# A Mamba2 block with two MLPs: the state decays sent through memory, the causal mask written by ScalarE, and another order in the chunk loop

**Profile.** One profiled execution on the slowest core, in us unless ns is written; L12 is line 12 of the kernel. 1 busy time (PEld: TensorE's weight loads), 2 busy tenths in 40 slices (PEclk: granted clock), 3 DMA queues, 4 the chain that ended last, 5 costly groups with the idle time before them and its releaser, 6 DMA issues.

```text
span 540.7 us, 8831 instructions
## 1 busy us (share of the span) xinstructions
PE 527.1 (97%) x3278; PEld 462.4 (86%) x3278; DVE 446.3 (83%) x664; ACT 331.1 (61%) x522; POOL 90.3 (17%) x138
## 2 busy tenths in 40 slices
PE   7998999999999999999999999999999999999995
PEld 6885677777778999999999999999999988999983
DVE  4995879877778989879887898889978999978765
ACT  6787757654745656555667655566576665576642
POOL 5305322574300000000050000000500000140003
PEclk9999999999999999999999999999999999999998
DMA  8545522100301433222233322223333224322602
GB/s 269 172 145 195 175 79 98 61 0 1 136 21 68 167 118 113 82 84 82 110 118 116 118 80 80 82 113 118 116 118 102 84 69 158 108 61 106 213 2 78
DMA packets 14298, 56.96 MB, mean 105 GB/s; under 512 B 1840, under 2 KB 1840, under 8 KB 11184
## 3 DMA queue, kind: packets, MB, share of 16 engines
q1 hardware_dynamic: 14256, 56.40, 30.1%
HBM read 51.67 MB, written 4.72 MB: 104 GB/s over the span
## 4 chain that ended last, share of the span: by engine, by line
PE 91%; DVE 3%; issue 2%; DMA 1%; POOL 1%; ACT 1%; SPq 0%; POOLq 0%; DVEq 0%; ACTq 0%
PE bank L519 28%; PE bank L521 28%; PE bank L520 27%; PE bank L526 2%; PE bank L635 1%; PE bank L639 1%; PE bank L625 1%; PE bank L645 1%; DMA resid<-in_x 1%; PE bank L621 1%; DMA pair_raw<-in_pairs 1%; PE bank L615 1%; DVE xbc L1315 0%; DVE att L1368 0%; DVE bn L1652 0%
## 5 line engine op out<-in xcount | busy, mean ns | idle before, releaser
L519 PE MATMUL bank<-t_hi,pair_hi 128*128 128x256 f32 x276 | 78.1, 283 | 1.6 <-issue 0.9
L521 PE MATMUL bank<-t_hi,pair_lo 128*128 128x256 f32 x276 | 77.4, 281 | 0.0
L520 PE MATMUL bank<-t_lo,pair_hi 128*128 128x256 f32 x276 | 77.3, 280 | 0.0
L519 PE MATMUL bank<-down_hi,g_hl 128*128 128x512 f32 x196 | 76.8, 392 | 0.1
L521 PE MATMUL bank<-down_hi,g_hl 128*128 128x512 f32 x196 | 76.7, 391 | 0.0
L520 PE MATMUL bank<-down_lo,g_hl 128*128 128x512 f32 x196 | 76.6, 391 | 0.0
L519 PE MATMUL bank<-act_hi,pair_hi 128*128 128x512 f32 (+1 forms) x204 | 73.0, 358 | 0.1
L521 PE MATMUL bank<-act_hi,pair_lo 128*128 128x512 f32 (+1 forms) x204 | 69.7, 342 | 0.0
L520 PE MATMUL bank<-act_lo,pair_hi 128*128 128x512 f32 (+1 forms) x204 | 69.5, 341 | 0.0
L1029 ACT ACTIVATE down_hi<-down_raw 128x1024 fp32r<-128x1024 f32 (+1 forms) x23 | 24.0, 1042 | 70.8 <-PE bank L521 70.8
L1516 DVE TENSOR_TENSOR pair_lo<-pair_raw,pair_hi 128x1024 fp32r<-128x1024 f32 x48 | 58.4, 1218 | 0.0
(11 more groups left out here) (201 smaller groups left out, 1329.5 us busy)
## 6 DMA issues: line engine op xcount, KB each, us to landing
raw<-in_units SPq DMA_DIRECT2D x24, 1024.0 KB, 4.7
down_raw<-in_downs SPq DMA_DIRECT2D x22, 512.0 KB, 3.3
pair_raw<-in_pairs SPq DMA_DIRECT2D x14, 512.0 KB, 4.5
pair_rests<-pair_lo SPq DMA_DIRECT2D x5, 512.0 KB, 5.1
pair_lo<-pair_rests SPq DMA_DIRECT2D x5, 512.0 KB, 3.3
resid<-in_x SPq DMA_DIRECT2D x8, 256.0 KB, 5.3
down_raw<-in_firsts_w SPq DMA_DIRECT2D x8, 256.0 KB, 3.1
out<-resid SPq DMA_DIRECT2D x8, 256.0 KB, 3.0
```

Of the source, the lines that this page charges most:

```text
L519: pe.matmul(dst, w_hi, m_hi, start=start, stop=False, skip_group_check=shared)
L520: pe.matmul(dst, w_hi, m_lo, start=False, stop=False, skip_group_check=shared)
L521: return pe.matmul(dst, w_lo, m_hi, start=False, stop=stop, skip_group_check=shared)
```

**Starting point.**

| what | before |
|---|---|
| median of 3 runs | 542.33 us |
| the profiled execution | 542.38 us |
| its span, first to last instruction | 540.7 us |
| granted TensorE clock, mean | 0.996 |
| TensorE (PE) busy | 527.1 us, 97% |
| VectorE (DVE) busy | 446.3 us, 83% |
| ScalarE (ACT) busy | 331.1 us, 61% |
| GpSimd (POOL) busy | 90.3 us, 17% |
| chain that ended last | PE 91%, DVE 3%, issue 2% |

**Reference program.**

```python
a = dt * A                                  # one decay exponent per token and head
cs = cumsum(a, over the tokens of a chunk)
Ldec = where(tri, exp(cs[q] - cs[k]), 0)    # the "decay" tile, 128 x 128 per head
att = einsum('qn,kn->qk', C, B) * Ldec
Yd = att @ (x * dt)                         # inside the chunk
dec_end = exp(cs[-1] - cs)                  # "to_end"
states = einsum(dec_end, B, x * dt)
g = exp(cs[-1])
S_next = g * S + states                     # the state handed to the next chunk
Yo = einsum(C, S, exp(cs))                  # "carry" holds exp(cs), ce = C * carry
y = (Yd + Yo + D * x) * silu(z)
h = res + y @ w_out.T                       # then rmsnorm and the MLP
```

**Modification.** The two matmuls with `ones` and the one with `never` go, in every chunk. In their place:

- `running_sums(half)`: two short matmuls per half make the running sums of 4 chunks and 4 heads at once, on 16 partitions of B_E. ScalarE takes one exponential (`from_start`) and stores it in a scratch tensor in memory; `load_carry(n)` reads a chunk's 2 KB back, spread to all 128 partitions, into a `carry` that is now double. The second call stands at it = 2, behind `scores(3)`.
- `mask(n)`: ScalarE writes the mask into B_D ahead of the `strict` matmuls, which add to it. One matmul before the first, `bank_set`, opens the bank.
- Chunk 0 has no earlier state: its `ce` and its decayed state are left out, and the state is a copy.
- `dt_t(1)` goes to B_E, and `h2_bank` is B_E for the first five chunks.
- From iteration 3 (`RAMP`) on, ScalarE does `h2_hi` and `square_hid` earlier in the iteration, VectorE `h2_lo` before `y_gate` and `h2_norm` behind `update_state`, and GpSimd puts `end_decays` first and `state_decays` last.

```diff
+        def steps_bank(half):
+
+            return B_E if half else B_D
+
         def h2_bank(n):
 
-            return bank[0] if 1 <= n < CPH + 1 else B_ST
+            return B_E if n < CPH + 1 else B_ST
...
+                wait(pool, d_ps, n)
                 pool.tensor_tensor(
-                    r_hl[:, :, :, :].rearrange("p s h q -> p (s h) q"),
-                    tri[:, :].rearrange("p (a q) -> p a q", a=1).to_broadcast([P, 2 * H, P]),
-                    a_hl[:, half, c, :, :].bitcast(F32).rearrange("p s (h a) -> p (s h) a", a=1)
-                        .to_broadcast([P, 2 * H, P]),
+                    r_hl[:, :, :, :],
+                    tri[:, :].rearrange("p (a b q) -> p a b q", a=1, b=1).to_broadcast([P, 2, H, P]),
+                    a_hl[:, half, :, c, :].bitcast(F32).rearrange("p s (h a) -> p s h a", a=1)
+                        .to_broadcast([P, 2, H, P]),
                     ALU.mult).then_inc(r_rdy, 1)
 
-            def decays(n):
+            def end_decays(n):
 
                 half, c = divmod(n, CPH)
                 pool.wait_ge(dec_exp, n + 1)
                 wait(pool, xs_rdy, n - 1)
                 pool.tensor_tensor(to_end[:, n % 2, :], decay[:, :, P - 1], dt_c[:, half, c, :], ALU.mult)\
                     .then_inc(end_rdy, 1)
-                pool.wait_ge(car_exp, n + 1)
+
+            def state_decays(n):
+
+                half, c = divmod(n, CPH)
+                if n == 0:
+
+                    return
+                pool.wait_ge(carry_in[n % 2], 16 * ((n + 1) // 2))
+                pool.wait_ge(conv_rdy, (half + 1) * CONV)
                 wait(pool, y_ps, n)
-                pool.tensor_tensor(ce[:, :, :], carry[:, :, :],
+                pool.tensor_tensor(ce[:, :, :], carry[:, n % 2, :, :],
...
+            def hidden_moments(n):
+                rms_of(1, NCH + n, hsq, n + 1)
+                pool.wait_ge(hid_rdy, n + 1)
+                pool.tensor_tensor(resid[:, n, :], resid[:, n, :], hid[:, :], ALU.add).then_inc(hx_rdy, 1)
+
             tri_times_a(0)
             tri_times_a(1)
-            decays(0)
+            end_decays(0)
             for it in range(NCH + 1):
+                if it < RAMP:
+                    tri_times_a(it + 2)
+                    end_decays(it + 1)
+                    state_decays(it + 1)
+                    if it == 1:
+                        hidden_moments(0)
+                    continue
+                if it + 1 < NCH:
+                    end_decays(it + 1)
                 if it + 2 < NCH:
                     tri_times_a(it + 2)
+                hidden_moments(it - 2)
                 if it + 1 < NCH:
-                    decays(it + 1)
-                if 1 <= it:
-
-                    rms_of(1, NCH + it - 1, hsq, it)
-                    pool.wait_ge(hid_rdy, it)
-                    pool.tensor_tensor(resid[:, it - 1, :], resid[:, it - 1, :], hid[:, :], ALU.add)\
-                        .then_inc(hx_rdy, 1)
+                    state_decays(it + 1)
+            hidden_moments(NCH - 1)
...
-                wait(pe, dec_exp, 2 * half)
+                if half:
+                    pe.wait_ge(from_start_rdy, 1)
                 for c in range(CPH):
-                    last = pe.transpose(B_D[:, c * P:c * P + 2 * H], dt_row[0:2 * H, c * P:(c + 1) * P],
+                    last = pe.transpose(steps_bank(half)[:, c * P:c * P + 2 * H], dt_row[0:2 * H, c * P:(c + 1) * P],
                                         ident[0:2 * H, 0:2 * H])
                 last.then_inc(dtt_ps, 1)
 
...
 
                 half, c = divmod(n, CPH)
                 tok = slice(c * P, (c + 1) * P)
-                wait(pe, dec_exp, n)
                 if n == 0:
-                    pe.wait_ge(dt_sum, 2)
-                    pe.wait_ge(ones_rdy, 4)
+                    pe.wait_ge(ones_rdy, 2)
                     pe.wait_ge(xn_rdy, NCH)
-                if n == 2:
-                    pe.wait_ge(dt_sum, 5)
-                pe.matmul(B_D[:, :], ident_r[:, :], flat(never[:, :, :]), start=True, stop=False)
+
+                pe.wait_ge(mask_rdy, n + 1)
                 pe.wait_ge(r_rdy, n + 1)
                 for i in range(2):
-                    last = pe.matmul(B_D[:, :], strict[:, :], flat(r_hl[:, i, :, :]), start=False, stop=i == 1)
+                    last = pe.matmul(B_D[:, :], strict[:, :], flat(r_hl[:, i, :, :]), start=False, stop=i == 1,
+                                     skip_group_check=True)
                 last.then_inc(d_ps, 1)
-                if n == 0:
-                    pe.wait_ge(xt_lo, NCH)
-                wait(pe, car_exp, n)
-                for i in range(2):
-                    last = pe.matmul(B_E[:, :], ones[:, :], flat(r_hl[:, i, :, :]), start=i == 0, stop=i == 1)
-                last.then_inc(e_ps, 1)
                 pe.wait_ge(conv_rdy, (half + 1) * CONV)
                 wait(pe, att_mul, n)
                 pe.matmul(B_S[:, :], xbc[:, half, 1, tok], xbc[:, half, 2:CONV, tok], start=True, stop=True)\
                     .then_inc(s_ps, 1)
 
+            def running_sums(half):
+
+                pe.wait_ge(soft, SOFT_STEPS * (half + 1))
+                if half == 0:
+                    pe.wait_ge(xt_lo, NCH)
+                else:
+                    pe.wait_ge(dt_sum, 5)
+                for i in range(2):
+                    last = pe.matmul(B_E[0:CPH * H, 0:P], a_hl[:, half, i, :, :].rearrange("p c h -> p (c h)"), tri_r[:, :], start=i == 0, stop=i == 1)
+                last.then_inc(sums_ps, 1)
...
+                    pe.wait_ge(ce_rdy, n)
...
-                    if n == 3:
-                        pe.wait_ge(h2t_lo, 1)
...
+                elif n == 0:
+                    pe.wait_ge(from_start_rdy, NHALF)
...
+                if i == 3:
+
+                    pe.wait_ge(ones_rdy, 2)
+                    pe.wait_ge(dt_sum, 2)
+                    pe.matmul(B_D[:, :], tri_r[:, :], act_hi[:, 0, 0, :], start=True, stop=True).then_inc(bank_set, 1)
                 if i % 2 and i < 8:
                     x_t(CPH + i // 2)
             bx_t(0)
             scores(0)
-            pe.wait_ge(xt_lo, NCH)
+            running_sums(0)
             fill(-1, 4)
             bx_t(1)
             for it in range(NCH):
                 if it + 1 < NCH:
                     scores(it + 1)
+                if it == 2:
+                    running_sums(1)
...
+            def mask(n):
+
+                if n == 0:
+                    act.wait_ge(masks, 4)
+                    act.wait_ge(bank_set, 1)
+                else:
+                    act.wait_ge(dec_exp, n)
+                act.activation(heads(B_D), never_f[:, :].rearrange("p (a q) -> p a q", a=1).to_broadcast([P, H, P]),
+                               ACT.Copy).then_inc(mask_rdy, 1)
+
+            def decays_from_start(half):
+                act.wait_ge(sums_ps, half + 1)
+                wait(act, scratch_in, 16 * half)
+                act.activation(from_start[:, :], B_E[0:CPH * H, 0:P], ACT.Exp).then_inc(from_start_rdy, 1)
+                act.wait_ge(from_start_rdy, half + 1)
+                act.dma_start(scratch[half].rearrange("c (h q) -> (c h) q", h=H), from_start[:, :]).then_inc(scratch_in, 16)
+
+            def load_carry(n):
+
+                half, c = divmod(n, CPH)
+                act.wait_ge(scratch_in, 16 * (half + 1))
+                wait(act, ce_rdy, n - 2)
+                wait(act, st_rdy, n - 1)
+                act.dma_start(carry[:, n % 2, :, :].rearrange("p h q -> p (h q)"),
+                              scratch[half, c:c + 1].to_broadcast([P, H * P])).then_inc(carry_in[n % 2], 16)
+
             def exps(n):
                 act.wait_ge(d_ps, n + 1)
                 wait(act, att_mul, n)
                 wait(act, end_rdy, n)
                 act.activation(decay[:, :, :], heads(B_D), ACT.Exp).then_inc(dec_exp, 1)
-                act.wait_ge(e_ps, n + 1)
-                wait(act, ce_rdy, n)
-                act.activation(carry[:, :, :], heads(B_E), ACT.Exp).then_inc(car_pre, 1)
-                act.wait_ge(car_pre, n + 1)
-                wait(act, st_rdy, n - 1)
-                act.activation(carry_last[:, n % 2, :], carry[:, :, P - 1], ACT.Copy).then_inc(car_exp, 1)
+                if n + 1 < NCH:
+                    mask(n + 1)
...
+                if i == 4:
+                    mask(0)
...
             exps(0)
             leave_between(-1, 4)
+            decays_from_start(0)
             scale_x(0)
             bx_copy(1)
+            load_carry(1)
             for it in range(NCH):
                 if it + 1 < NCH:
                     exps(it + 1)
+                if it == 2:
+                    decays_from_start(1)
                 leave_between(it, 0)
+                if it >= RAMP:
+                    h2_hi(it - RAMP)
+                    square_hid(it - 2)
                 if it + 1 < NCH - 1:
                     scale_x(it + 1)
                 if it == 0:
...
                 else:
```

(100 more changed lines are left out.)

**After the run.** The edit cost 2.1% of the run time.

The changed kernel takes 553.56 us (median; 552.96 to 554.99) against 542.27 us for the kernel before: a ratio of 1.0214, 95% interval 1.0191 to 1.0236. It is 2.1%, about 11.3 us, slower. The forecast was 544.4 us.

What follows compares the result with a forecast made beforehand. The prediction took TensorE to bound the chunk loop: 5.4 us behind after the second running sums, 2.8 us given back by `scores(4)` to `scores(7)`, a few tenths of small waits, summed to +2.4 us: 544.4 us, range 541.0 to 547.0.

Steps and rivals of the forecast that it cites:

- TensorE waits 6 to 7 us at the second running sums: Behind `scores(3)` at it = 2: TensorE arrives at 77 us, VectorE's split ends at 84.1 us, perhaps 0.5 us earlier.
- The wait costs its own length: In the chunk loop, any new wait of TensorE is added to the end; here it stands for 6 to 7 us.
- The new order of the loop has slack: Outside the second running sums, the new order and the carries' transfers have slack; no cost was counted.
- The matmuls taken out of chunks 4 to 7 give back 2.8 us, as TensorE bounds the loop: `scores(4)` to `scores(7)`: each gives back 0.7 us, 4 x 0.7 = 2.8 us, with TensorE's matmuls back to back.
- The first three chunks keep 0.5 us of their saving: First three chunks: only 0.5 us is kept, since TensorE can't get ahead of ScalarE freeing the bank at 62.2 us.
- 5.4 us behind: After the wait at the second running sums, TensorE is this far behind the old kernel.
- a few tenths: Later iterations: small waits vanish or appear, a few tenths of a us.

**Why the prediction was wrong.**

The prediction said 544.4 us, 541 to 547, most likely slower; the kernel took 553.6 us against 542.3 us before. The direction and the place of the largest loss were right, the size was not, and several of its steps missed. **The main cause of the outcome is the place of the second `running_sums`**: TensorE meets it in iteration 2, right behind `scores(3)`, 6.2 us before VectorE has finished the step decays that it multiplies. With that call alone moved behind the next two pieces of TensorE's work the kernel took 546.3 us, 7.3 of the 11.3 us less. The second cause is the turned order of the loop: putting it back alone gave 550.5 us, and both edits together 544.1 us.

- *TensorE waits 6 to 7 us at the second running sums.* The length was right: 6.2 us in the profile. Its place was not. TensorE arrived at 80.3 us and not at 77, and VectorE finished the step decays at 86.5 us and not at 83.6; the two errors of about 3 us cancel in the wait but not in the time. The next projection matmul began 8.7 us later than before (86.71 and 78.04 us), where 5.4 us was forecast.
- *The wait costs its own length.* Wrong. In the 2 us stretches behind it the granted clock was 0.50, and 12 matmuls came 0.43 instead of 0.23 us apart, 2.4 us more. With 24 matmuls that nobody reads put into the wait, the clock stayed at 1.00 there and the time fell by 2.2 us, to 551.4 us.
- *The new order of the loop has slack.* Wrong, and put at nothing without a row: `h2_norm` moved on VectorE from the head of an iteration to behind the attention tile, the gate and the state, while TensorE's transposes that read it stayed at the end of the iteration. They waited 2.8 us in iteration 3 and 4.1 us over iterations 3 to 6, once with the half clock behind. The order of before is worth 3.1 us with the early sums and 2.2 us without them.
- *The matmuls taken out of chunks 4 to 7 give back 2.8 us, as TensorE bounds the loop.* Wrong. In the kernel before the other engines need 9.04 and 9.06 us for two iterations running there (from one square of `hid` on ScalarE to the next, by way of the moments, `r_hl`, `to_end` and `ce` on GpSimd and the gate and output on VectorE), TensorE 8.05 us. TensorE showed no wait only because it came into these iterations behind the others; its margin to `r_hl` shrank from 4.0 to 1.4 to 0.4 us, so there was next to nothing left to gain. Freed of three matmuls a chunk, with the early sums and the new order undone, it waited 3.0 us for the state and `r_hl`; 2.8 us of extra matmuls in the same chunks cost 0.3 us. Perhaps half of those 3.0 us come from one piece of VectorE that overlapped one of GpSimd and took 2.86 instead of 1.42 us; that wasn't tested.
- *The first three chunks keep 0.5 us of their saving.* Not seen: at `scores(3)` the changed kernel was 2.1 us late. Of this 1.0 us stood before the loop began and comes from the execution, as the same code began its loop as early as before in other profiles. About 1.0 us goes with a low clock of some 3 us between 50 and 55 us: with both edits, `scores(3)` came 1.2 us late in a profile with such a fall, and 0.2 us late in one without, on code that is the same up to there and with the same wait of 2.0 us for the mask. With the mask back on TensorE the wait was 1.4 us, the clock fell all the same, and the time was 543.6 us against 544.1 us, within the noise of both. What decides over the fall stays open. ScalarE also waited 3.0 us for the store of the decays before the second chunk's exponential in the changed kernel; that its place costs time was not tried.

The sum of the forecast (5.4 us behind, less 2.8 us given back and a few tenths) is +2.4 us; on 542.3 us this makes 544.7 and not the 544.4 us that it named. Measured from landmark to landmark in the two profiles, the changed kernel was 8.7 us behind right after the early sums, 2.4 us more were lost to the half clock, and from `scores(4)` to `scores(7)` the distance grew from 10.2 to 14.1 us, where it was to shrink. With the sums moved later it grew there by 4.3 us, and with the order put back as well by 1.3 us, so some 3 us of this growth belong to the new order and the half clock behind its wait. At the end it was 12.6 us in these profiles and 11.3 us in the medians. The two main causes, 9.5 us together when both were undone, leave 1.6 to 1.8 us that no run takes apart: the low clock near 52 us, the late piece of VectorE and the transfers through memory are all in it.

**What to carry to other kernels.**

When an instruction with a new input goes into the stream of the engine that bounds, compare its arrival there with the end of its input, and price the wait with the clock behind it and not by its length alone. An engine that shows no wait may still not be the one that bounds: measure the period of the other engines from one landmark to the same landmark an iteration later, before counting on time saved there. A piece moved later on one engine has to be checked against the reader that did not move.

**What the runs showed of the hardware.**

TensorE did nothing from 80.3 to 86.5 us; the granted clock was 1.00 up to 84 us, 0.77 from 84 to 86 us, 0.50 from there to 90 us, and 1.00 again from 92 us. Near 52 us, with the same code up to there and the same wait of 2.0 us, one profile shows 0.50 and another 1.00. The times of the changed kernels spread with it: 541.8 to 546.6 us for one of them, with mean granted clocks of 0.998 to 0.991. The kernel before, run beside it, had such executions too, but fewer: 21 of 23 took 542.1 to 543.4 us, two 544.7 and 545.8 us, at 0.994 and 0.991.

Two elementwise pieces that overlapped on VectorE and GpSimd slowed each other, and the one that began second more: with VectorE first, 1.42 us on VectorE and 2.82 us on GpSimd; with GpSimd first by 0.12 us, 1.90 us on GpSimd and 2.86 us on VectorE (1.22 and 1.90 us alone). A small shift in time so moved 1.4 us from one engine to the other.

A small transfer through memory took longer than it looks. The store of 8 KB landed 4.5 us after its issue at 52.0 us, where the DMA engines were 92% and then 42% busy in the stretches around it, and 2.4 us after its issue at 87.2 us, where they were 3% busy; and the loads that spread a chunk's decays to 128 partitions 3.0 to 5.1 us. ScalarE, which issues both, stood for the first:

```profile
56.94 0.60 ACT L1005 ACTIVATE decay<-bank 128x512 f32<-128x512 f32 x1 [2.98 <-DMA decays_of_state<-from_start]
```

The Trainium skill, "DMA: Bandwidth & Descriptors", section "Anatomy of one DMA — SWDGE (gpsimd) path", puts the fixed part of a DMA issued on that path at about 2 us, most of it the receipt of the write. The transfers here were issued by ScalarE and not on that path; all their rows lie above the figure, the store at 87.2 us by 0.4 us.
